# Combination weights of the experts: rows spread over partitions through DRAM instead of turned matrices

### What does this kernel compute?

```python
cap = int(LOAD_FACTOR * K * Tt // E)                      # 38
probs, pos, idx, einp = jax.vmap(...)(x, logits)          # probs, pos, idx: tokens x 2
...
o = jnp.einsum('eth,eho->eto', jax.nn.silu(h * g), w_c_proj) + b_c_proj
...
def collect(eo, i, p, pr):
    sel = eo[i, p]
    return jnp.sum(pr[..., None] * sel, axis=1)
return jax.vmap(collect)(o, idx, pos, probs)
```

### What was edited?

The two slot numbers of each token, less 0, 114 and 228 for the three chunks, and the two probabilities are packed as 8 columns for each input. One transpose in each iteration (step 3) turns all 64 columns, ScalarE copies them, and SyncE writes these 64 rows to DRAM and reads them back into `spread`, the same 64 rows on each of 114 partitions. From step 8 on VectorE compares `spread` with the number of the partition and so writes `ct` directly, in three operations for each input, one a step. Only the columns of the packed rows are turned.

```diff
         prod = core.sb("m_prod", [P, 2, N, E])
         diff = core.sb("m_diff", [P, N])
         ex = core.sb("m_ex", [P, N])
-        prob = core.sb("m_prob", [P, 2, N])
+        PARTS = 2 * NCH + 2
+        packed = core.sb("m_packed", [P, N, PARTS])
+        backs = packed[:, :, 0:2 * NCH].rearrange("p b (k j) -> p k j b", j=NCH)
+        prob = packed[:, :, 2 * NCH:PARTS].rearrange("p b k -> p k b")
+        rows_of = core.sb("m_rows_of", [N * PARTS, P])
+        rows_at = nc.dram_tensor("m_rows_at", [N * PARTS, P], F32).ap()
+        spread = core.sb("m_spread", [CHUNK, N, PARTS, P])
+        number = core.sb("m_number", [P, 1])
         pos = core.sb("m_pos", [P, 2, N])
         over = core.sb("m_over", [P, 2, N])
         key = core.sb("m_key", [P, 2, N])
-        back = core.sb("m_back", [P, 2, N])
         disp = core.sb("m_disp", [P, 2, SLOTS])
-        comb = core.sb("m_comb", [P, 2, SLOTS + PAD])
-        comb2 = core.sb("m_comb2", [P, SLOTS])
+        second = core.sb("m_second", [CHUNK, NCH * P])
         xt = core.sb("m_xt", [P, E, N, K])
         hb = core.sb("m_hb", [P, 2, N * K])
...
         @block.sync
         def _(sp):
             with sp.Fori(1, core.loop_end, STEP) as i:
+                sp.wait_ge(sem["row"], i + STEP)
+                sp.dma_start(rows_at, rows_of[:]).then_inc(sem["rows_out"], 16)
+                sp.wait_ge(sem["rows_out"], i // (STEP // 16) + 16)
+                sp.dma_start(spread[:].rearrange("p b k t -> p (b k t)"),
+                             rows_at.rearrange("r t -> (r t)").unsqueeze(0).broadcast_to([CHUNK, N * PARTS * P])
+                             ).then_inc(sem["rows_in"], 16)
...
-                def turn_combine(n):
-                    pe.wait_ge(sem["comb"], i + BATCH * (n + 1))
-                    pe.wait_ge(sem["ct"], i + BATCH * n)
-                    for j in range(NCH):
-                        ins = pe.transpose(psum[0:CHUNK, 0, j * P:(j + 1) * P],
-                                           comb[:, n % 2, j * CHUNK:(j + 1) * CHUNK], core.ident)
-                    ins.then_inc(sem["ct_ps"], BATCH)
+                def turn_packed():
+                    pe.wait_ge(prob_chain.sem, i - 1 + STEP)
+                    pe.wait_ge(sem["row"], i)
+                    pe.transpose(psum[0:N * PARTS, 0, 0:P], packed[:].rearrange("p b k -> p (b k)"),
+                                 core.ident).then_inc(sem["row_ps"], STEP)
...
-                    if k % NF == NF - 1 and k < STEPS:
-                        turn_combine(k // NF)
+                    if k == 3:
+                        turn_packed()
...
-                def combine_copy(n):
-                    act.wait_ge(sem["ct_ps"], i + BATCH * (n + 1))
-                    act.copy(ct[:, n, :], psum[0:CHUNK, 0, 0:NCH * P]).then_inc(sem["ct"], BATCH)
+                def packed_copy():
+                    act.wait_ge(sem["row_ps"], i + STEP)
+                    act.copy(rows_of[:], psum[0:N * PARTS, 0, 0:P]).then_inc(sem["row"], STEP)
...
-                    if k % NF == 0 and k:
-                        combine_copy(k // NF - 1)
+                    if k == 3:
+                        packed_copy()
...
-                combine_copy(N - 1)
...
-                ins = dve.scalar_tensor_tensor(out=back[:], in0=pos[:], scalar=float(K - 1), in1=idxf[:], op0=ALU.min, op1=ALU.add)
+                link(dve.scalar_tensor_tensor(out=backs[:, :, 0, :], in0=pos[:], scalar=float(K - 1), in1=idxf[:], op0=ALU.min,
+                                              op1=ALU.add))
+                for j in range(1, NCH):
+                    ins = dve.tensor_scalar(backs[:, :, j, :], backs[:, :, 0, :], float(-j * CHUNK), None, ALU.add)
                 chain.last(dve, ins)
...
             def iteration(i, ahead):
-                def combine(n):
-                    if n >= 2:
-                        dve.wait_ge(sem["ct_ps"], i + BATCH * (n - 1))
-                    c = comb[:, n % 2, 0:SLOTS]
-                    dve.tensor_scalar(c, core.slot, back[:, 0, n:n + 1], prob[:, 0, n:n + 1], ALU.is_equal, ALU.mult)
-                    dve.tensor_scalar(comb2[:], core.slot, back[:, 1, n:n + 1], prob[:, 1, n:n + 1], ALU.is_equal,
-                                      ALU.mult).then_inc(sem["c2"], BATCH)
-                    dve.wait_ge(sem["c2"], i + BATCH * (n + 1))
-                    dve.tensor_tensor(c, c, comb2[:], ALU.add).then_inc(sem["comb"], BATCH)
-                    dve.wait_ge(sem["comb"], i + BATCH * (n + 1))
+                def combine(n, part):
+                    chunks = lambda ap: ap.rearrange("p (j t) -> p j t", j=NCH)
+                    if n == 0 and part == 0:
+                        dve.wait_ge(sem["rows_in"], i // (STEP // 16) + 16)
+                    if part < 2:
+                        out = ct[:, n, :] if part == 0 else second[:]
+                        ins = dve.scalar_tensor_tensor(out=chunks(out), in0=spread[:, n, part * NCH:(part + 1) * NCH, :],
+                                                       scalar=number[0:CHUNK, 0:1],
+                                                       in1=bc(spread[:, n, 2 * NCH + part, :], 1, NCH),
+                                                       op0=ALU.is_equal, op1=ALU.mult)
+                        if part == 1:
+                            ins.then_inc(sem["c2"], BATCH)
+                    else:
+                        dve.wait_ge(sem["c2"], i + BATCH * (n + 1))
+                        dve.tensor_tensor(ct[:, n, :], ct[:, n, :], second[:], ALU.add).then_inc(sem["ct"], BATCH)
+                        dve.wait_ge(sem["ct"], i + BATCH * (n + 1))
 
                 for k in range(STEPS):
-                    if k == 1:
-                        combine(0)
-                    if k % NF == 0 and k:
-                        combine(k // NF)
+                    if k >= STEPS - 3 * N:
+                        combine((k - STEPS + 3 * N) // 3, (k - STEPS) % 3)
                     dve.wait_ge(sem["h"], i + k + 1)
...
+            dve.tensor_tensor(z[:, 0, 0:P], core.ident, core.slot[:, 0:P], ALU.mult).then_inc(sem["number"], 1)
+            dve.wait_ge(sem["number"], 1)
+            dve.tensor_reduce(number[:], z[:, 0, 0:P], AX_X, ALU.add).then_inc(sem["number"], 1)
```

More of the change, by code:

```diff
@@ L2841, in moe @@
         sem = sems(core, "m", "xn xnT_ps xnT logit_ps logit top idx oh diff eexp prob count_ps used pos key "
-                              "disp xt_ps xt h_ps h g_ps z act o_ps oT comb ct_ps ct or_ps orow y_ps x_out c1 c2", "stored padded")
+                              "disp xt_ps xt h_ps h g_ps z act o_ps oT row_ps row ct or_ps orow y_ps x_out c1 c2", "stored padded rows_out rows_in number")
         ln = LayerNorm(core, "mln")
@@ L3093, in _ @@
         def _(pool):
-            pool.memset(comb[:, :, SLOTS:], 0.0)
             pool.memset(o_all[:, N * SLOTS:], 0.0).then_inc(sem["padded"], 1)
```

### Where does the old version spend its time?

The page is one execution under the profiler, slowest core; times in us unless marked ns, Lnnn a source line. Parts: engine busy times, 40 slices in busy tenths (PEclk is TensorE's granted clock), DMA queues, the critical chain, the costliest instruction groups (busy, mean ns, idle before and its releaser), DMA issues. The chain is left out here.

```text
span 2289.0 us, 51098 instructions
## 1 busy us (share of the span) xinstructions
PE 1809.8 (79%) x16165; PEld 1325.4 (58%) x16174; DVE 1725.6 (75%) x4051; ACT 1455.0 (64%) x2603; POOL 1212.8 (53%) x1170
## 2 busy tenths in 40 slices
PE   2777777699999953454478689999958999999998
PEld 2555555366666641222245467777745777777776
DVE  4899997488898859999868568888846665666653
ACT  1788888477777744555445368777725666666665
POOL 2556566388888866888767458888840000000000
PEclk7799999699999985555589789999979999999999
DMA  5000000111101021000000000000000000000000
GB/s 144 1 1 0 0 0 2 31 24 25 30 22 29 19 78 34 0 0 0 1 1 0 12 7 9 8 6 6 1 1 1 10 9 9 0 9 9 9 9 10
DMA packets 63115, 32.46 MB, mean 14 GB/s; under 512 B 27736, under 2 KB 59568, under 8 KB 63024
## 3 DMA queue, kind: packets, MB, share of 16 engines
q1 hardware_dynamic: 60576, 30.42, 5.0%
q10 hardware_dynamic: 2448, 0.90, 0.2%
HBM read 27.12 MB, written 4.19 MB: 14 GB/s over the span
## 5 line engine op out<-in xcount | busy, mean ns | idle before, releaser
L3189 DVE SCALAR_TENSOR_TENSOR m_z<-psum,bias_col,m_hb 128x304 f32<-128x304 f32 x256 | 135.1, 532 | 145.1 <-ACT m_hb L3034 136.8
L182 POOL TENSOR_SCALAR mln_ve<-mln_mv 128x4 f32<-128x4 f32 x16 | 3.8, 238 | 432.2 <-DVE mln_mv L160 432.2
L3034 ACT ACTIVATE m_hb<-psum,bias_col 128x304 f32<-128x304 f32 x256 | 131.3, 513 | 140.3 <-PE psum L2930 137.7
L2933 PE MATMUL psum<-m_xt,w_gate 128*128 128x304 f32 x512 | 174.3, 422 | 7.6 <-DVE m_z L3189 7.2
L1412 POOL TENSOR_TENSOR x_gated<-x_score,x_gate 128x1232 f32<-128x1232 f32 x64 | 168.6, 2635 | 12.5 <-ACT x_score L1347 9.5
L2930 PE MATMUL psum<-m_xt,w_fc 128*128 128x304 f32 x512 | 174.2, 422 | 0.6 <-ACT m_xt L3026 0.6
L2942 PE MATMUL psum<-m_hid,w_proj 128*128 128x304 f32 x512 | 170.2, 419 | 0.0
L470 POOL TENSOR_SCALAR_AFFINE_SELECT a_prob<-a_prob 128x1024 f32<-128x1024 f32 x128 | 137.8, 1100 | 51.2 <-ACT a_prob L515 50.5
L1354 ACT COPY x_pT<-psum 77x512 f32<-77x512 f32 x256 | 136.0, 582 | 44.7 <-PE psum L1225 43.2
L1419 POOL TENSOR_TENSOR x_gated<-x_gated,x_rden 128x1232 f32<-128x1232 f32 x64 | 143.9, 2249 | 35.7 <-DVE x_rden L1498 30.6
L509 ACT ACTIVATE a_prob<-psum 128x1024 f32<-128x1024 f32 x128 | 129.7, 1031 | 51.0 <-PE psum L619 30.4
(11 more groups left out here) (405 smaller groups left out, 5525.2 us busy)
## 6 DMA issues: line engine op xcount, KB each, us to landing
x_ctx<-in_ctx_dram SPq DMA_DIRECT2D x32, 154.0 KB
x_mask<-in_mask_BxSxS_ik_dram SPq DMA_DIRECT2D x64, 77.0 KB, 2.6
x_resident<-in_x_dram SPq DMA_DIRECT2D x8, 512.0 KB, 7.5
out_dram<-x_resident SPq DMA_DIRECT2D x8, 512.0 KB, 3.2
x_gate<-in_fside_BxSxS_dram SPq DMA_DIRECT2D x16, 154.0 KB, 2.5
w_fc<-in_L_ffn_w_c_fc_dram SPq DMA_DIRECT2D x1, 2048.0 KB, 9.1
w_gate<-in_L_ffn_w_gate_dram SPq DMA_DIRECT2D x1, 2048.0 KB, 14.2
const<-in_const_dram SPq DMA_DIRECT2D x1, 607.0 KB, 6.1
```

Source lines behind the costliest of these rows:

```text
L2933: pe.matmul(psum[:, 4 + k % 2, 0:N * K], core.w_gate[:, e, f * P:(f + 1) * P], rhs, start=True, stop=True).then_inc(sem["g_ps"], PER_STEP)
L3034: act.activation(hb[:, k % 2, :], psum[:, 2 + k % 2, 0:N * K], ACT.Identity, bias=bias[:, fcb + k:fcb + k + 1]).then_inc(sem["h"], PER_STEP)
L3189: dve.scalar_tensor_tensor(out=z[:, k % 2, :], in0=psum[:, 4 + k % 2, 0:N * K], scalar=bias[:, gb + k:gb + k + 1], in1=hb[:, k % 2, :], op ...
```

### How fast was the old version?

| | |
|---|---|
| median of 3 runs | 2290.37 us (2282.25 to 2297.09) |
| the profiled execution: its own time | 2291.06 us |
| the profiled execution: its span | 2289.0 us |
| mean granted TensorE clock | 0.881 of full speed |
| busy over the span | PE 1809.8, DVE 1725.6, ACT 1455.0, POOL 1212.8 us |
| busy from 2140 to 2200 us | PE 58.93, DVE 36.27, ACT 37.86, POOL 2.56 us; granted clock 1.00 |
| DMA queue q1 | 60576 packets, 30.42 MB |
| turns of the weights (`m_comb`, L2950) | 192 transposes, first at 1737.9, last at 2271.0 us |

### Faster or slower?

Change in run time: +7.1%.

The changed kernel takes 2454.7 us (median of 4 runs, 2446.97 to 2457.82) against 2290.93 us before: ratio 1.0709, 95% interval 1.0685 to 1.0733. The profiled execution, the fastest of the four, took 2446.97 us, with a span of 2445.1 us and a mean granted TensorE clock of 0.863.

The account below looks back on a forecast made before the run. The prediction took TensorE to set the pace, with VectorE ahead until the transfer stops it. From 2290 us, less 13 for compute, plus 168 for waiting and 15 for TensorE restarting, it gave 2460 us, range 2365 to 2570.

Parts of the forecast that it names:

- The main term: Before z of step 8, VectorE waits for the rows read back from DRAM: 21 us in each of 8 iterations, 168 us.
- The rate of the read: Read of 3,648 KB into 114 partitions, costed at w_gate's 2048 KB in 14.2 us: 25 us, landing near 36 us.
- The rival: Read spread over only 6 DMA engines takes 35 us instead of 25, kernel 2540 us; chance 0.4.
- TensorE restarting after idleness: After the standstills in the 8 iterations, TensorE loses some 15 us more.
- The gain in compute: Expert steps without the transfer: removed transposes and wait, against longer VectorE work, gain about 13 us.
- the turns: Expert steps with transposes take 1.86 us against 1.54 us; 64 removed save 20 us, one kept per iteration costs under 2 us in all.
- gate matmul wait: TensorE's 0.85 us wait behind the first weights on VectorE disappears, saving 7 us over 8 iterations.
- new waits: Steps where VectorE also ranks the next inputs: 2 us of added wait in each of 7 iterations, 14 us.
- The other side: Strongest opposite case: transfer lands before step 8, only the saved transposes show, 2277 us or a little less.

### Why was the prediction right?

The forecast was 2460 us with a range of 2365 to 2570; the measured time is 2454.7 us. The main cause of the loss: VectorE works in program order, and at step 8 of each iteration it waits for 3,648 KB that were asked for 9 us into the iteration and take 24.5 us to land. That stops it for 22.4 us and TensorE for 20.0 us, 8 times. With the same transfers waited for only at the end of the steps, the kernel took 2275.2 us, 179.5 us less. This mechanism is the forecast's own. The 25 us for the transfer, on which its size rests, came out by luck, as told below.

**The main term** was said to be 21 us in each of 8 iterations, 168 us. Measured: 20.0 us and 160.1 us. Its parts, counted from the iteration's first hidden matmul at 2268.62 us: the rows copied at about 7.5 us (measured 7.0), the write another 2.6 us (1.76), the read 25 us (24.55), the landing near 36 us (33.6), step 8 due at about 13 us (VectorE began to wait at 11.6 us: 2302.25 less 22.03 less 2268.62). The landing came 2.4 us and the due time 1.4 us earlier than forecast, and so the difference held within 1 us. Between the stop of VectorE and that of TensorE lay about 2 us (22.4 less 20.0), as forecast.

**The rate of the read** was taken from the load of `w_gate`, 2048 KB in 14.2 us or 148 GB/s. The read's 3.735 MB in 24.55 us are 152 GB/s. The number fits, the step behind it does not, in two ways. First, `w_gate` did not have the DMA engines to itself: in the kernel before, two other loads of 2048 KB (that of `w_proj` by the size of its tile, 128 partitions of 4,096 float32) were issued within 1 us of it (start us, us, instruction). The second view is the window of the 14.2 us; its last two figures are the busy share of the 16 DMA engines and GB/s.

```profile
844.65 0.37 SPq L1600 DMA_DIRECT2D w_fc<-in_L_ffn_w_c_fc_dram  x1
845.07 0.58 SPq L1601 DMA_DIRECT2D w_gate<-in_L_ffn_w_gate_dram  x1
845.87 4.56 SPq L1602 DMA_DIRECT2D w_proj<-in_L_ffn_w_c_proj_dram  x1
```

```profile
845.00:859.30 14.30, 0.36 (x4) 0.34 (x4) 7.37 (x33) 3.90 (x9) 6.06 (x11) 0.50 0.93 327
```

The set of engines moved 327 GB/s, 0.93 of it busy, and 148 GB/s is only what one of several loads got of it. At 327 GB/s the read would have taken 11.4 us. Second, the read ran on about 6 of the 16 engines, at 0.36 of the set busy, each of them moving some 25 GB/s (152 / 6). With 128 partitions the same read, 4.19 MB, took 11.77 us: 356 GB/s from issue to landing, 0.96 of the set busy in a window inside that read. One load's part of a shared set and a lone read on 6 engines have nothing in common; that the two rates agree is a coincidence.

**The rival** of a read over only 6 engines, with 35 us and 2540 us, had the mechanism right and its price wrong. Its 35 us is given without a source. It would fit the first slice of the page before, 144 GB/s at five tenths of the engines, or 18 GB/s for each, and 3.735 MB over 6 of those. The window of the three loads has 22 GB/s for each (327 / (0.93 x 16)), which makes an estimate of 28 us; with rows of 32 KB for each partition an engine reached 25 GB/s. The rule is in the Trainium skill, "DMA: Bandwidth & Descriptors", section "Why a DMA increments its semaphore by 16 and not by 1": a transfer is split over the largest number of engines up to 16 that divides the slowest dimension of both its source and its destination, which makes 6 for 114 and 16 for 128. The shares of 0.36 and 0.96 measured here agree with it.

**TensorE restarting after idleness** was put at some 15 us. The granted clock stood at 0.50 (1.2 GHz) for the last 15 us of a wait and about 4 us after it, and a pair of matmuls took 1.38 us instead of 0.68 us. From the stage's first hidden matmul on, TensorE's busy time is 538.4 us, and 520.2 us with the wait moved to the end of the steps: 18.2 us for 8 waits. Between waits of 20 us and of 7 us it hardly changes: with the read over 128 partitions the waits are 7 us long and the busy time is 19.1 us higher.

**The gain in compute** was put at 13 us: 20 us for the turns and 7 us for a gate matmul wait, less 2 us for the turn that stays and 14 us of new waits where VectorE also ranks the next inputs; that sum is 11 us, and 13 us was written, a slip that is small here. With the transfer off the path the kernel took 2275.2 us against 2290.2 us for the kernel before in the same session, 15 us less. The turns that went, less those that stayed, saved 18.4 us of TensorE's busy time in the stage (538.6 to 520.2 us), as forecast, and the gate matmul wait of 7.2 us is gone. The term that was mis-sized is the new waits: 8.7 us in all, 1.2 us in each of 7 iterations, at the end of the steps, and not 2 us. VectorE's new operations took 611 ns for the two that compare and 551 ns for the addition, against 0.6 to 0.65 us for each.

**The other side**, 2277 us if the transfer landed before step 8, is what the kernel took within 2 us with the wait at the end of the steps (2275.2 us). Its price was right; its condition, a landing before step 8, was not met.

### What carries over to other kernels?

A preparation that is moved from compute to a transfer has to be asked for early enough: set the time from issue to landing against the time until the first engine that runs in program order reaches its wait, and count everything behind that wait as stopped. Here a gain of 15 us in compute stood against 8 times 20 us. Before a large transfer is costed by bytes, look at how many DMA engines its shape gets, and take a rate only from a load that ran alone, or from all that ran with it. Here filling 14 more partitions that nobody reads more than halved the transfer (24.55 to 11.77 us), and the kernel took 2345.0 us. Splitting the read in two, so that the first user waits for the first half only, did nearly as much: 2360.3 us. Both are still slower than the kernel before, 2289.1 us in that session; the two together were not tried.

### What did the runs show of the hardware?

- A read over 114 partitions kept 0.34 to 0.38 of the 16 DMA engines busy and took 24.55 us for 3.735 MB; the same over 128 partitions kept 0.96 busy and took 11.77 us for 4.19 MB.
- Such a read, 134 GB/s in the mean of a window, took nothing from TensorE: it was busy for 28.00 of 28 us beside it, at a granted clock of 1.00.
- Three loads of 2048 KB in flight together moved 327 GB/s with 0.93 of the DMA engines busy, while the one issued second took 14.2 us, which by its own bytes is 148 GB/s.
- The write of 64 rows of 512 B to DRAM took 1.76 us from issue to landing, less than the 2.6 us of a load of 77 KB.
- After a standstill of 20 us the granted clock stayed at 0.50 for some 4 us; over 8 such waits TensorE was busy 18.2 us longer for the same matmuls, on top of the waits. With 8 waits of 7 us it was 19.1 us.
